# Splitting of query and key units shared between VectorE and GpSimd, in a kernel of attention and mixture of experts

### Which function is being tuned?

```python
mod = (silu(c) @ wmod).reshape(6, 512)          # sa, ca, ga, sb, cb, gb
ga, gb = (keep |.| >= 0.25, sign kept)
h = layernorm(x) * (1 + ca) + sa
# bitnet_linear(x, w, scale): s = max(mean(|w|, axis=1), 1e-8)
#   nan_to_num((x @ sign(w / s).T) * (s * scale), nan=0, posinf=1e6, neginf=-1e6)
q, k, v = bitnet_linear(h, q_w), bitnet_linear(h, k_w), bitnet_linear(h, v_w)
out = softmax(q @ k.T / sqrt(16)) @ v
x = x + ga * bitnet_linear(out, o_w)
h = layernorm(x) * (1 + cb) + sb
x = x + gb * (moe(h) + shared(h))
```

### What does the change do?

- VectorE splits units 0 to 3 (the keys and the queries of groups 0 and 1) and scales V directly after them. The other six units are computed after the work on modulation and the output weights; ScalarE copies each to SBUF, and GpSimd cleans and splits them and stores the parts itself, before its other work.
- The modulation columns and the mean absolute weights are computed as columns, with the matrix as the stationary operand and one moving column, instead of as rows that are copied and transposed.
- The shares of group 0's maxima become sixteen, between pieces of the other work; the second half of x is loaded ahead of wmod, the loads of the rings have a new order, and the loads of queries for later groups wait for GpSimd's stores.
- The signs are written to a tensor of their own name at the same place, also float32.

```diff
@@ SyncE @@
             load_x(0)
+            load_x(1)
             sp.dma_start(wmod_sb[:, :, 0:2 * D], wmod_k[:, :, 0:2 * D]).then_inc(wmod_in[0], 16)
-            load_x(1)
...
+            store_parts(0)
+            store_parts(1)
+            sp.wait_ge(k_ones, 1)
             for b in range(2):
-                sp.wait_ge(parts_out[b], PARTS_OUT)
-            load_max(0, 0, 0)
+                sp.wait_ge(parts_out[b], 32)
+            load_k(0, 0)
+            store_parts(2)
+            store_parts(3)
+            sp.wait_ge(cols_mm, 3)
+            for half in range(2):
+                sp.wait_ge(parts_out[half], 64)
+                load_q(0, 0, half)
+            load_k(1, 1)
             for half in range(2):
                 load_q(1, 1, half)
+            load_max(0, 0, 0)
@@ GpSimd @@
+            def split_late(u):
+
+                v, hi = late[:, u, :], late_hi[:, u % 2, :]
+                pool.wait_ge(late_read, u + 1)
+                if u >= 2:
+                    pool.wait_ge(late_out[u - 2], 64)
+                link(nc.gpsimd.tensor_scalar(hi, v, 0.0, 0.0, ALU.mult, ALU.is_equal))
+                link(nc.gpsimd.tensor_scalar(hi, hi, 1.0, BIG / FLT_MAX, ALU.mult, ALU.add))
+                link(nc.gpsimd.tensor_scalar(sign_row, v, 0.0, FLT_MAX, ALU.max, ALU.min))
+                link(nc.gpsimd.tensor_scalar(v, v, 0.0, -FLT_MAX, ALU.min, ALU.max))
+                link(nc.gpsimd.tensor_tensor(v, v, sign_row, ALU.add))
+                link(nc.gpsimd.tensor_tensor(v, v, hi, ALU.mult))
+                link(nc.gpsimd.tensor_copy(hi.bitcast(f32r), v))
+                link(nc.gpsimd.tensor_tensor(v, v, hi, ALU.subtract))
+                cols = slice(u % 2 * HALF, (u % 2 + 1) * HALF)
+                for b in range(2):
+                    r = slice(b * G * DH, (b + 1) * G * DH)
+                    for part, src in ((0, hi), (1, v)):
+                        pool.dma_start(q_parts_d[2 * (u // 2 + 1) + b, part, :, :, cols].rearrange("d h n -> (d h) n"),
+                                       src[r]).then_inc(late_out[u], 16)
+
+            pool.wait_ge(v_ready, 2)
...
+            split_late(0)
+            copy_v(0, 0)
+            split_late(1)
+            copy_v(1, 1)
+            for u in range(2, LATE_UNITS):
+                split_late(u)
@@ ScalarE @@
+            for u in range(LATE_UNITS):
+                n = EARLY + V_UNITS + u
                 act.wait_ge(qkv_mm, n + 1)
...
+                nc.scalar.activation(late[:, u, :], ps[:, 2 + n % 2, :], ACT.Copy,
+                                     scale=scol[:, 2 + u // 2:3 + u // 2]).then_inc(late_read, 1)
@@ VectorE @@
-            for n in range(FIRST_UNITS):
+            for n in range(EARLY):
                 split_unit(n)
...
+            for half in range(V_UNITS):
+                scale_v(half)
+            period(0, first=True, divisors=(), wait_sent=False, stop=LEAD)
             mod_columns()
@@ TensorE @@
+            def mod_as_columns(o, j, chunks=range(KC)):
+
+                for n in chunks:
+                    for k in range(KC):
+                        last = mm(o[:, n:n + 1], wmod_sb[:, k, j * D + n * P:j * D + (n + 1) * P], c_si[:, k:k + 1], k, KC)
+                if KC - 1 in chunks:
+                    last.then_inc(cols_mm, 1)
...
             for j in range(2):
-                mod_as_row(j, ps[0:1, 2 + j, :], column_of_c)
-            for j in range(2):
-                pe.wait_ge(row_out, j + 1)
-                to_columns(ps[:, 1, KC * j:KC * (j + 1)], mod_row[:, j, :], 0, KC).then_inc(cols_mm, 1)
+                mod_as_columns(ps[:, 1, KC * j:KC * (j + 1)], j)
+            transpose_xn(1)
 
             pe.wait_ge(abs_ready, 1)
+            for n in range(QK_TILES):
+                w = D if n == 0 else (n - 1) * P
+                for k in range(KC):
+                    mm(ps[:, 0, n:n + 1], absw[:, k, w:w + P], ones[:, 0:1], k, KC)
             for k in range(KC):
-                mm(ps[:, 0, :], ones[:], absw[:, k, 0:D], k, KC)
-            for k in range(KC):
-                last = mm(ps[:, 3, 0:2 * KV], ones[:], absw[:, k, D:], k, KC)
-            last.then_inc(w_sums, 1)
-            transpose_xn(1)
...
+                last = mm(ps[:, 0, KV:2 * KV], ones[:], absw[:, k, D + KV:], k, KC)
+            last.then_inc(cols_mm, 1)
...
+            first, second = range(0, 2), range(2, KC)
+            sums_of_o(first)
             share(0)
-            unit(FIRST_UNITS + 1)
+            sums_of_o(second)
             share(1)
-            mod_row_of(4)
+            gate_row(2, first)
             share(2)
-            mod_columns(3)
-            mod_columns(4)
-            unit(FIRST_UNITS + 2)
+            gate_row(2, second)
             share(3)
-            unit(FIRST_UNITS + 3)
+            mod_as_columns(ps[:, 1, 0:KC], 3, first)
             share(4)
-            unit(FIRST_UNITS + 4)
+            mod_as_columns(ps[:, 1, 0:KC], 3, second)
             share(5)
-            gate_row(5)
+            mod_as_columns(ps[:, 1, KC:2 * KC], 4, first)
             share(6)
-
+            mod_as_columns(ps[:, 1, KC:2 * KC], 4, second)
+            share(7)
+            gate_row(5, first)
+            share(8)
+            gate_row(5, second)
+            share(9)
+            for u in range(LATE_UNITS):
+                late_unit(u)
+                share(10 + u)
+
+            pe.wait_ge(late_read, LATE_UNITS)
+            pe.wait_ge(o_scaled, 1)
             pe.wait_ge(mod_read, 2)
             pe.wait_ge(mcol_ready, 1)
             group(0, 0, first=True)
```

More of the change, by code:

```diff
@@ L25 @@
 TILES = (TOPK * S - E) // P + E
-PARTS_OUT = 32 * QK_TILES
+EARLY = 4
+V_UNITS = 2
+LATE_UNITS = 2 * QK_TILES - EARLY
+ALL_UNITS = EARLY + V_UNITS + LATE_UNITS
+PIECES = 10 + LATE_UNITS
+FLT_MAX = 3.4028234663852886e38
 LN_EPS = 1e-5
@@ L37 @@
 LEAD = 46
-FIRST_UNITS = 7
-SHARES = 7
 assert len(PERIOD) % MAX_BANKS == 0
@@ L85, in build @@
         rx = sb("rx", [P, TT * D])
+        sgu_at = nc.sbuf_base
         sgu_sb = sb("sgu_sb", [P, KC, 2 * SI])
+        sign_r = nc.alloc_sbuf_tensor_at("sign_r", [P, KC, D + 2 * KV], f32, offset=sgu_at)
         r5 = sb("r5", [P, KC * D])
@@ L112, in build @@
         xn = r2[:].rearrange("p (t n) -> p t n", n=D)
+        late = r2[:, 0:3072].rearrange("p (u n) -> p u n", n=HALF)
+        late_hi = r2[:, 3072:4096].rearrange("p (b n) -> p b n", b=2)
         hT = r3[:].rearrange("p (k n) -> p k n", k=KC)
@@ L187, in build @@
         parts_ready, v_ready, v_ones = sem("parts_ready"), sem("v_ready"), sem("v_ones")
+        late_read = sem("late_read")
+        late_out = [sem(f"late_out{u}") for u in range(LATE_UNITS)]
         parts_out = [sem("parts_out0"), sem("parts_out1")]
@@ L302, in load_inv @@
                     .then_inc(inv_out[half], 16)
-                sp.wait_ge(mod_mm, 6)
+                sp.wait_ge(qkv_mm, ALL_UNITS)
                 sp.wait_ge(inv_out[half], g * 16 + 16)
@@ L312, in load_inv, with store_parts @@
                              .to_broadcast([G, DH, HALF])).then_inc(o_in[par][half], 16)
-            for n in range(2 * QK_TILES):
+            def store_parts(n):
                 m, half = divmod(n, 2)
@@ L323, in _, with late_tile @@
                     sp.dma_start(dst, parts_st[r, n % 2]).then_inc(parts_out[n % 2], 16)
[L324 to L335, removed]
-            for b in range(2):
-                sp.wait_ge(parts_out[b], PARTS_OUT)
-            load_max(0, 0, 0)
+            store_parts(0)
+            store_parts(1)
+            sp.wait_ge(k_ones, 1)
+            for b in range(2):
+                sp.wait_ge(parts_out[b], 32)
[7 more added lines that the diff above has]
+            load_k(1, 1)
             for half in range(2):
                 load_q(1, 1, half)
+            load_max(0, 0, 0)
+            def late_tile(m):
+                for half in range(2):
+                    sp.wait_ge(late_out[2 * m + half], 64)
             def group(g, par, first=False, last=False, loads=True):
@@ L351, in group @@
                     sp.wait_ge(scores, g * 32 + 16)
+                    if first:
+                        late_tile(0)
                     load_q(g + 2, par, 0)
@@ L363, in _ @@
             group(0, 0, first=True)
-            with sp.Fori(0, 2) as i:
+            group(1, 1)
+            late_tile(1)
+            late_tile(2)
+            with sp.Fori(1, 3) as i:
+                group(i * 2, 0)
                 group(i * 2 + 1, 1)
-                group(i * 2 + 2, 0)
-            group(5, 1)
-            sp.wait_ge(mod_mm, 6)
+            sp.wait_ge(mod_mm, 2)
             sp.dma_start(x_res, x_t).then_inc(x2_in, 16)
@@ L445, in keep_from_zero, with copy_v @@
                 link(nc.gpsimd.tensor_tensor(row, row, sign_row, ALU.mult))
-            pool.wait_ge(v_ones, 1)
+            def split_late(u):
[18 more added lines that the diff above has]
+            pool.wait_ge(v_ready, 2)
+            def copy_v(g, par):
```

(158 more changed lines are left out.)

28 lines of the change are left out of this document (3 added, 25 removed).

### What does the profiler show before the change?

One profiled execution on the slowest core, in us unless ns is written; L12 is line 12 of the kernel. 1 busy time (PEld: TensorE's weight loads), 2 busy tenths in 40 slices (PEclk: granted clock), 3 DMA queues, 4 the chain that ended last, 5 costly groups with the idle time before them and its releaser, 6 DMA issues.

```text
span 761.1 us, 11131 instructions
## 1 busy us (share of the span) xinstructions
PE 685.9 (90%) x3168; PEld 318.9 (42%) x3169; DVE 512.5 (67%) x1018; ACT 351.5 (46%) x440; POOL 116.0 (15%) x118
## 2 busy tenths in 40 slices
PE   3899897999999999999999999995999999999993
PEld 2443264333333333333333332332664466667541
DVE  4485777899999999989899894079232234445245
ACT  2521001677776777767677778703410023333311
POOL 2004003200100101010010100045107100000064
PEclk9999868899999999999999999997679999999997
DMA  8636121712221522215125330151204234544354
GB/s 325 273 100 176 28 55 43 263 44 72 70 72 37 191 69 78 70 43 198 46 76 174 123 129 30 34 231 56 110 1 175 100 94 142 156 147 139 109 173 173
DMA packets 38764, 88.03 MB, mean 116 GB/s; under 512 B 9489, under 2 KB 10129, under 8 KB 37073
## 3 DMA queue, kind: packets, MB, share of 16 engines
q1 hardware_dynamic: 28080, 52.55, 22.3%
q0 software_dynamic: 6192, 27.00, 10.1%
q10 hardware_dynamic: 4464, 8.13, 2.9%
HBM read 55.28 MB, written 32.11 MB: 115 GB/s over the span
## 4 chain that ended last, share of the span: by engine, by line
PE 65%; DVE 20%; issue 6%; DMA 3%; POOL 3%; ACT 2%; DVEq 0%; POOLq 0%; SPq 0%; ACTq 0%
PE ps L1071 27%; DVE mxh L819 14%; PE ps L1240 14%; PE ps L1201 14%; PE ps L1403 3%; PE ps L1377 2%; POOL wgu_sb L542 2%; PE ps L1226 1%; PE ps L1397 1%; DVE tmp L915 1%; ACT rx L625 1%; PE ps L1097 1%; DMA wgu_sb<-moe_d,pos 1%; PE ps L1206 1%; DMA r<-inv_d 1%
## 5 line engine op out<-in xcount | busy, mean ns | idle before, releaser
L819 DVE TENSOR_REDUCE mxh<-ps 128x1 f32<-128x512 f32 x512 | 319.2, 681 | 45.5 <-PE ps L1201 39.1
L625 ACT ACTIVATE rx<-ps 128x1024 f32<-128x1024 f32 x256 | 250.4, 1022 | 100.4 <-PE ps L1226 99.9
L1201 PE MATMUL ps<-k_ring,q_ring 48*128 48x512 f32 x512 | 192.6, 461 | 20.3 <-DVE mxh L819 12.0
L1201 PEld LDWEIGHTS ps<-k_ring,q_ring 48*128 48x128 f32 x512 | 83.5, 186 | 190.2 <-DVE mxh L819 165.1
L1226 PE MATMUL ps<-q_ring,k_ring 50*128 50x512 f32 x512 | 150.4, 437 | 3.0 <-issue 1.6
L1240 PE MATMUL ps<-rx,r 128*32 128x512 f32 x1024 | 137.2, 608 | 0.8 <-ACT rx L625 0.7
L1071 PE MATMUL ps<-r,sgu_sb 128*128 128x512 f32 x208 | 97.5, 629 | 2.0 <-ACT r L652 2.0
L1226 PEld LDWEIGHTS ps<-q_ring,k_ring 50*128 50x128 f32 x512 | 71.5, 187 | 18.0 <-ACT rx L625 11.6
L486 POOL TENSOR_TENSOR r<-r (+1 forms) x16 | 20.4, 1277 | 331.7 <-DMA r<-inv_d 331.7
L1014 DVE TENSOR_SCALAR r<-ps,mcol 128x128 f32<-128x128 f32 x124 | 42.2, 403 | 32.6 <-PE ps L1377 32.6
L1071 PEld LDWEIGHTS ps<-r,sgu_sb 128*128 128x128 f32 x208 | 41.5, 202 | 53.1 <-issue 50.7
(11 more groups left out here) (164 smaller groups left out, 496.7 us busy)
## 6 DMA issues: line engine op xcount, KB each, us to landing
r<-rows_d SPq DMA_DIRECT2D x31, 256.0 KB, 2.9
moe_d<-r ACTq DMA_DIRECT2D x31, 256.0 KB, 2.1
rows_d<-c_bc POOLq DMA_DIRECT2D x3, 2560.0 KB, 11.9
wgu_sb<-in_wmod SPq DMA_DIRECT2D x1, 4096.0 KB, 23.1
q_parts_d<-wgu_sb SPq DMA_DIRECT2D x16, 256.0 KB, 3.2
q_ring<-q_parts_d SPq DMA_DIRECT2D x32, 128.0 KB, 2.7
o_d<-r SPq DMA_DIRECT2D x16, 256.0 KB, 2.1
r<-in_wd SPq DMA_DIRECT2D x1, 4096.0 KB, 12.8
```

The lines of the kernel that those rows point to most:

```text
L625: nc.scalar.activation(probs[:, (2 * s + i) % 4, :], ps[:, 2 * i:2 * i + 2, :].rearrange("p b n -> p (b n)"), ACT.Exp, scale=DH ** -0.5).t ...
L819: V.reduce_max(mxh[:, half, at:at + 1], bank, AX).then_inc(max_read, 1)
L1201: T.matmul(bank, q_ring[rows_, par, half, i, t * P:(t + 1) * P], k_ring[rows_, par, kh * HALF:(kh + 1) * HALF], start=True, stop=True)\
```

### How long did it take before?

| | us |
|---|---|
| median of 3 runs | 762.9 (761.35 to 763.02) |
| the profiled execution, its own time | 762.62 |
| its span in the profile | 761.1 |
| TensorE busy | 685.9 (90%) |
| VectorE busy | 512.5 (67%) |
| ScalarE busy | 351.5 (46%) |
| GpSimd busy | 116.0 (15%) |

### What did the forecast say?

TensorE was taken to set the pace ahead of attention: units from near 37 us, units and V to 62, remaining work to 122, joints 2, so attention near 124, 7 us sooner, plus 1 us from the clock: 755 us, 748 to 763.

### What happened to the run time?

The edit cost 1.5% of the run time.

The changed kernel takes 771.45 us (767.47 to 777.27, 4 executions) against 762.12 us for the kernel before: a ratio of 1.015, 95% interval 1.0101 to 1.02. By the ratio it is slower by about 11 us of 762, between the medians by 9.3; 755 us were forecast. The profiled execution took 772.34 us, its span is 770.8.

What follows compares the result with a forecast made beforehand.

Steps and rivals of the forecast that it cites:

- should stay hidden: GpSimd beside the first attention groups: six late units, some 85 us with DMA issues, would cost no time, queries being wanted later.
- starts near 124 us: End of the part ahead of attention: TensorE's summed work to 122 us plus 2 us of joints, attention 7 us sooner.
- units and V: TensorE ahead of attention: the four early units and V, 13.7 + 11.6 us from near 37, end near 62 us.
- slots, sums, gate rows, columns and late units: TensorE after V: 10.3 us sums and gate rows, 10.2 columns, 20.6 six late units, 18.5 for 45 slots, to 122.
- V's products: TensorE after the four early units: V priced at 11.6 us.
- the first 64 column instructions: TensorE at the start: modulation columns as 64 weight loads at 0.16 us each, 10 us after 15.1.
- the four units: TensorE from near 37 us: the four early units priced at 13.7 us.
- A steadier clock adds about 1 us: TensorE's granted clock: steadier after the change, a further gain of about 1 us beyond attention's 7 us.
- the joints: Joints between TensorE's pieces ahead of attention: 2 us in all, added to 122 us.
- The rival that was named: Single-column products leave TensorE's clock low, each load doubles, 176 loads cost 14 us more, end near 769; slower had 0.12.
- 7 us faster: Ahead of attention: with six splits taken from VectorE, attention starts 7 us sooner.

### Why was the prediction wrong?

**The cause.** The new order put waits of TensorE at three places where the kernel before had none or a shorter one: 4.8 us for the query ring, 2.2 us for VectorE before the first score, 1.4 us behind a transfer at 222 us. The last two were each followed by a stretch near half clock (21 us at 0.59 and 14 us at 0.51), and that ate the work taken off VectorE and more. (Behind the wait for the ring the clock was low too, 0.68 from 70 to 98 us, but it was no higher, 0.69, when that wait was cut.) With two of them taken out and the one for the query ring cut to 2.2 us (the burst of expert loads and zero fills issued before GpSimd's splits, the late modulation columns copied earlier by VectorE, the query ring loaded sooner) and the rest of the change kept, the kernel took 759.85 us, 1.0018 times the kernel before (0.9981 to 1.0055), where the changed kernel stands at 1.015. Taken out one at a time they gave nothing that can be measured (771.3, 769.6 and 769.6 us against 771.45); a gain of less than some 7 us would not have shown there.

**GpSimd's work "should stay hidden": wrong, and the one item that a run by itself confirms in the time.** I asked only whether the split query tiles would come in time; they did. I did not ask what else stands behind them in GpSimd's program. The splits took 77 us (105.6 to 182.3; 85 were forecast), and with 19 us of other row work behind them they moved its burst of loads and fills from 135 to 202 us, where it met the store of the attention output: that took 7.8 us instead of about 2, the load of the sums 8.7, VectorE waited in order (2.1 us), TensorE after it (1.4 us), and TensorE ran at half clock (eight products in 1.86 instead of 0.99 us) until 238 us. The interval between two copies of the attention output by ScalarE grew from 22.6 to 27.3 us. Issued late in the kernel before, with no splits, the same burst cost 1.02% (0.6 to 1.44). The Trainium skill, DMA: Bandwidth & Descriptors, section Issuing engines are not separate DMA queues, says that transfers started by different engines run on the same 16 DMA engines and interleave. The trace agrees: the bulk was issued by GpSimd, the store by SyncE, and the DMA engines were 0.94 busy from 210 to 220 us.

**Attention "starts near 124 us": 129.45.** The sum added up TensorE's own work, to 124 us, and had no term for the query ring. SyncE issued six loads of keys, 3.6 us, and then stored the third and fourth units before it loaded queries, so TensorE stood 4.8 us before its first slot; that is nearly all of the miss. What I had priced came out well as a whole: units and V ended at 63 us (forecast 62), and slots, sums, gate rows, columns and late units took 59.4 us from there without that wait (forecast 59.6). This is in part luck, since inside the first of these terms were off against each other: V's products took 7.3 us for 11.6, while the first 64 column instructions took 13.5 for 10 and the four units 15.3 for 13.7.

**"A steadier clock adds about 1 us": wrong in sign.** The mean granted clock fell from 0.954 to 0.940 in the profiled executions. After 2.2 us of waiting for VectorE the clock was 0.61 and 0.54 (1.2 GHz for most of the time instead of 2.4) from 130 to 150 us, and the first 30 us of attention took 3.9 us longer than before. With the late columns copied earlier the first output copy came 6.7 us sooner (one execution of each). I had counted the work of each engine at a fixed price and the joints at 2 us, while a joint also sets the price of what follows.

**The rival that was named** (single columns leave the clock low, end near 769) came near in time, and in part by its price: at the start a column load took 0.21 us instead of 0.16. That the clock was the reason is not shown: the granted clock reads 1.00 there (15.3 to 28.8 us). Later it fits, with 0.22 us at a clock of 0.52. But it isn't the main cause: with all columns kept and only the three moves made, the slowdown was gone. With the first ones rows again as well, the kernel took 757.54 us against 759.85; 2 to 4 us are likely there. No run made the later columns rows again.

**What VectorE's relief bought.** With the three moves the kernel is level with the one before, not 7 us faster. TensorE's waits for VectorE's maxima ahead of attention, 5.7 us before, did go (0.4 us in the changed kernel). But the units begin 6 us later than before (40.6 against 34.7 us), and in attention nothing of VectorE's work was removed. GpSimd's arithmetic beside it is not the reason: without six of the eight operations of each split the time stayed (759.51 us).

**Open.** How the 10 us divide among the three waits, and whether one removed alone raises the price of the next; why the low clock after the first score lasted to 139 us (kernel before), 150 (changed) or 160 (changed, with the burst moved), and why it fell for some 8 us even where TensorE did not wait there; and why the query ring loaded sooner showed 764 us in its profiled execution and 770 in the median.

### What carries over to other kernels?

When work is moved to an idle engine, look at what stands behind it in that engine's program: here the splits' own arithmetic cost nothing that was measured, but it delayed bulk transfers of experts and zeros into a place where a 256 KB store was on the path. Add to a sum of engine work the transfers that each first use waits for, in the order in which one queue issues them. And where a short wait of TensorE can be followed by a low clock, try the removal of several waits together before giving up on them: removed one at a time they showed gains of 4 to 7 us only in their own stretch of the trace, and in one execution the next wait took most of that back, while together they brought 10 us.

### What did the hardware show?

Waits of TensorE of 1.4 to 2.2 us were followed by 14 to 31 us at about half clock, although TensorE was then busy 95% or more: 1.42 us and a clock of 0.51 from 224 to 238 us, 2.2 us and 0.59 from 129 to 150 in the changed kernel; 2.2 us and 0.56 from 129 to 160 with the burst moved; 1.45 us and 0.54 from 168 to 183 with the late columns copied early. The time to recover differed between executions of nearly the same order.

While GpSimd computed, VectorE operations on 16 columns took up to 1.28 us instead of 0.18, and not every one did. The Trainium skill, SBUF — State Buffer, section Who interferes with whom, says that a VectorE instruction with two inputs in SBUF contends with a GpSimd instruction that reads SBUF. The trace agrees for scalar_tensor_tensor (1.13 us) and tensor_tensor (1.10 us with the burst moved), both with two SBUF inputs, and the maxima, which read PSUM, kept their 0.68 us. But a tensor_scalar with one SBUF input stretched as well, to 1.28 us with the burst moved and 1.18 with most of GpSimd's cleaning left out, which that sentence does not cover.

Of the late columns, 16 instructions with one moving column on a 128x128 float32 operand took 1.88 us while the granted clock was 1.00 (79.7 to 83.5 us of the changed kernel), 0.12 each, and 3.50 us, 0.22 each, where it was 0.52 (84.0 to 94.4). The first 64 took 0.21 each from 15.3 to 28.8 us, at a granted clock of 1.00, and 10.6 us together at 0.65 with the burst moved; the cause of that is not shown.
